# A two-layer graph network: ScalarE fetches one gather in 128 by single rows, and the first layer's edge MLP and histogram move by one supertile

## The edit

The row-fetched places are now m = 7, 11 and 15. At 7 and 15 SyncE fetches as before; at 11 (from the second round on) ScalarE fetches the 128 rows of the eighth block, 8 or 12 in a supertile from m = 12 to m = 9 of the next round, in both layers. The new buffer lies in the memory of `same_sb`, and the mask rows are stored in two rows, so that one DMA loads them where two did. In layer 0 the first half of the next supertile's edge MLP goes to the head of the supertile on TensorE, ScalarE and VectorE, the second half to its end; the histogram's matmuls and its addition run one supertile later. Cut:

```diff
-    X_AT = (U // 2 - 1, U - 1)
+    X_AT = (7, 11, 15)
+    ACT_X = 1
+    ACT_STEPS = {12: (0, 12), 13: (12, 8), 14: (20, 8), 15: (28, 12), 0: (40, 8), 1: (48, 8), 2: (56, 12), 3: (68, 8), 4: (76, 8),
+                 5: (84, 12), 6: (96, 8), 7: (104, 8), 8: (112, 8), 9: (120, 8)}
...
-        got_x = [sq_sb[:, i * J * 2 * D:(i + 1) * J * 2 * D] for i in range(2)]
+        got_x = [sq_sb[:, 0:SC], same_sb[:, 0:2 * SC].bitcast(F32), sq_sb[:, SC:2 * SC]]
...
# GpSimd, gather
+                if m == X_AT[ACT_X] and not since(i, 1):
+                    pool.wait_ge(same_stored, 64)
...
# ScalarE
-                for s in range(2):
-                    act.dma_start(seg_sb[k][s:s + 1, :], same_row[bass.ds(t * SC + s * SEAM, SC)].rearrange("(a n) -> a n", a=1)).then_inc(landed[k], 16)
+                act.dma_start(seg_sb[k][0:2, :], seg_rows[:, bass.ds(t * SC, SC)]).then_inc(landed[k], 16)
+
+            def fetch_rows(t, i, m, table, idx_landed, used, landed):
+
+                target = i + 1 if m >= X_AT[ACT_X] else i
+                if isinstance(i, int) and (target == 0 or target * U + X_AT[ACT_X] >= ST):
+                    return
+                if m == X_AT[ACT_X]:
+                    act.dma_start(row_idx[ACT_X][:, :], hw_src[bass.ds(target * 3 + ACT_X, 1), :]).then_inc(idx_landed[ACT_X], 16)
+                if m not in ACT_STEPS:
+                    return
+                first, n = ACT_STEPS[m]
+                if first == 0:
+                    act.wait_ge(idx_landed[ACT_X], target * 16)
+                    act.nop(nofuse=True)
+                    act.wait_ge(used, t)
+                    act.nop(nofuse=True)
+                _, vals = nc.values_load_multi_w_load_instructions(
+                    row_idx[ACT_X][0:1, first:first + n], engines=[mybir.EngineType.Activation],
+                    min_val=0, max_val=N - 1, skip_runtime_bounds_check_because="an edge's source is a node")
+                for r in range(n):
+                    p = first + r
+                    act.dma_start(got_x[ACT_X][p:p + 1, (HT - 1) * D:HT * D], table[bass.ds(vals[r], 1), :]).then_inc(landed[ACT_X][p * 2 // P], 16)
...
             def layer0(t, u, k, i, m, last=False):
+                if not last:
+                    edge_hid(t + 1)
+                    if within(t + 3):
+                        load_attr(t + 3, 1 - k)
+                fetch_rows(t, i, m, node_table, row_idx_in, xT_done, rows_in)
                 if since(t, 1):
                     rows_copy(t - 1, u + k - 1, 1 - k, back_done, stored, rows_ready)
                     rows_store(t - 1, 1 - k, scan_rows, stored, rows_ready)
...
                 act.dma_start(tile_rows(first_rows, t), zeros[:, :]).then_inc(zeroed, 16)
                 if not last:
-                    edge_mlp(t + 1)
-                    if within(t + 3):
-                        load_attr(t + 3, 1 - k)
+                    edge_out(t + 1)
...
# ScalarE, layer1, at its end
                 act.activation(msg_sb[:, :], bank[5][:, :], ACT.Identity, bias=b2_sb[:, :]).then_inc(m_ready, 1)
+                fetch_rows(t, i, m, node_table1, row1_idx_in, bT_done, rows1_in)
...
# TensorE
             def layer0(t, u, k, i, m, last=False):
+                if not last:
+                    edge_hid(t + 1, u + k, 1 - k)
+                pe.wait_ge(seg_in[k], u * 16 + 16)
+                if since(t, 1):
+                    pe.wait_ge(run_done, t)
+                mask(sel01, 4, k).then_inc(mask_done, 1)
+                if since(t, 1):
+                    histogram(t - 1, HT)
                 gather_done(got_in, got_x_in, rows_in, u, k, i, m)
...
                 transpose_rows(2 + k, gathered(k, m)).then_inc(xT_done, 1)
                 if since(t, 1):
                     back(t - 1, 1 - k, run_done, rows_ready, back_done)
-                pe.wait_ge(seg_in[k], u * 32 + 32)
-                if since(t, 1):
-                    pe.wait_ge(run_done, t)
-                mask(sel01, 4, k).then_inc(mask_done, 1)
                 if not last:
-                    edge_mlp(t + 1, u + k, 1 - k)
-                histogram(t, H_LAST if last else HT)
...
+                    edge_out(t + 1)
...
# VectorE
             def layer0(t, u, k, i, m, last=False):
+                if not last:
+                    edge_hidden(t + 1)
                 dve.wait_ge(xT_done, t + 1)
...
                 V.tensor_tensor_scan(run_sb[k][:, :], bank[4][:, :], msg_sb[:, :], start, ALU.mult, ALU.add).then_inc(run_done, 1)
-                if not last:
-                    edge_hidden(t + 1)
+                if since(t, 1):
+                    add_counts(t - 1)
                 n = H_LAST if last else HT
-                if since(t, 1):
-                    dve.wait_ge(hist_mm, t)
                 one_hot(hot_hi, hi_sb, t, n, NP)
                 one_hot(hot_lo, lo_sb, t, n, NC)
...
```

More of the change, by code:

```diff
@@ L49, in build @@
     FULL, TAIL = ST // U, ST % U
-    X_AT = (U // 2 - 1, U - 1)
+    X_AT = (7, 11, 15)
+    ACT_X = 1
+    ACT_STEPS = {12: (0, 12), 13: (12, 8), 14: (20, 8), 15: (28, 12), 0: (40, 8), 1: (48, 8), 2: (56, 12), 3: (68, 8), 4: (76, 8),
+                 5: (84, 12), 6: (96, 8), 7: (104, 8), 8: (112, 8), 9: (120, 8)}
     PLAIN_ODD = [m for m in range(1, U, 2) if m not in X_AT]
-    assert P % ROWS_PER_LOAD == 0 and TAIL <= X_AT[0] and FULL >= 3
+    assert P % ROWS_PER_LOAD == 0 and TAIL <= X_AT[0] and FULL >= 3 and U == 16 and SE // HC < P - 1
     H_LAST = HC - HT * (ST - 1)
@@ L62, in build @@
     first_rows = nc.dram_tensor("first_rows", (2 * SE + P * NC, D), F32, kind="Internal").ap()
-    same_row = nc.dram_tensor("same_row", (E,), BF16, kind="Internal").ap()
+    seg_rows = nc.dram_tensor("seg_rows", (2, SE), BF16, kind="Internal").ap()
     with ExitStack() as ctx:
@@ L93, in build @@
         prev_sb = sb("prev_sb", [P, 1], I32)
-        same_sb = sb("same_sb", [P, HC], BF16)
+        same_sb = sb("same_sb", [P, HC + HC % 2], BF16)
         hi_sb = sb("hi_sb", [P, HC], BF16)
@@ L139, in build @@
         got_sb = [sb(f"got_sb{i}", [P, J * 2 * D]) for i in range(2)]
-        got_x = [sq_sb[:, i * J * 2 * D:(i + 1) * J * 2 * D] for i in range(2)]
-        row_idx = [sb(f"row_idx{i}", [1, P], I32) for i in range(2)]
+        got_x = [sq_sb[:, 0:SC], same_sb[:, 0:2 * SC].bitcast(F32), sq_sb[:, SC:2 * SC]]
+        row_idx = [sb(f"row_idx{i}", [1, P], I32) for i in range(3)]
         attr_sb = [sb(f"attr_sb{i}", [2 * EA, SC]) for i in range(2)]
@@ L170, in build @@
         zeroed = sem("zeroed")
-        got_x_in, row_idx_in, rows_in = sems("got_x_in"), sems("row_idx_in"), [sems(f"rows_in{b}") for b in range(2)]
+        got_x_in, row_idx_in, rows_in = sems("got_x_in", 3), sems("row_idx_in", 3), [sems(f"rows_in{b}") for b in range(3)]
         hid_lin = sem("hid_lin")
@@ L185, in build @@
         seg1_in, held_rows_in, got1_in, stored1 = sems("seg1_in"), sems("held_rows_in"), sems("got1_in"), sems("stored1")
-        got1_x_in, row1_idx_in, rows1_in = sems("got1_x_in"), sems("row1_idx_in"), [sems(f"rows1_in{b}") for b in range(2)]
+        got1_x_in, row1_idx_in, rows1_in = sems("got1_x_in", 3), sems("row1_idx_in", 3), [sems(f"rows1_in{b}") for b in range(3)]
         m01_done, lim_done, aT_done, aT_ready, held_done = [sem(s) for s in ("m01_done", "lim_done", "aT_done", "aT_ready", "held_done")]
@@ L208, in by_rows @@
         def by_rows(i, m):
-            return m in X_AT and (m == X_AT[1] or since(i, 1))
+            return m in X_AT and (m == X_AT[-1] or since(i, 1))
         def gathered_into(k, m):
@@ L218, in gather_count @@
         def gather_count(u, k, i, m):
-            if m == X_AT[0]:
+            if m in X_AT[:-1]:
                 return i * ((HT - 1) * 16) + HT * 16
-            if m == X_AT[1]:
+            if m == X_AT[-1]:
                 return i * ((HT - 1) * 16) + (HT - 1) * 16
@@ L228, in rows_count @@
         def rows_count(i, m):
-            return i * (P // 2 * 16) + (P // 2 * 16 if m == X_AT[1] else 0)
+            return i * (P // 2 * 16) + (P // 2 * 16 if m == X_AT[-1] else 0)
         def blocks(t, c0, n=CH):
@@ L303, in _ @@
             sp.wait_ge(prep_step, 2)
-            sp.dma_start(same_row.rearrange("(p c) -> p c", p=P), same_sb[:, :]).then_inc(same_stored, 16)
+            p0, r0 = SE // HC, SE % HC
+            p1, r1 = SEAM // HC, HC - SEAM % HC
+            sp.dma_start(seg_rows[0:1, 0:p0 * HC].rearrange("a (p c) -> (a p) c", c=HC), same_sb[0:p0, 0:HC]).then_inc(same_stored, 16)
+            sp.dma_start(seg_rows[0:1, p0 * HC:SE], same_sb[p0:p0 + 1, 0:r0]).then_inc(same_stored, 16)
+            sp.dma_start(seg_rows[1:2, 0:r1], same_sb[p1:p1 + 1, HC - r1:HC]).then_inc(same_stored, 16)
+            sp.dma_start(seg_rows[1:2, r1:SE].rearrange("a (p c) -> (a p) c", c=HC), same_sb[p1 + 1:P, 0:HC]).then_inc(same_stored, 16)
             def fetch_row_idx(i, b, landed):
-                sp.dma_start(row_idx[b][:, :], hw_src[bass.ds(i * 2 + b, 1), :]).then_inc(landed[b], 16)
```

(50 more changed lines are left out.)

## The program it belongs to

```python
# N = 12,500 nodes of 64 features; E = 400,000 edges, sorted by dst
h = maximum(layernorm(x), 0)
# layer 0
x_t = leaky_relu(h @ W1n + b1n, 0.1) @ W2n + b2n                 # per node
e_t = leaky_relu(edge_attr @ W1e + b1e, 0.1) @ W2e + b2e         # per edge, from 32 features
agg = segment_sum(x_t[src] * e_t * dp_scale, dst)
x   = x + layernorm(h + agg * res_w) * gamma + beta
# layer 1
h   = maximum(layernorm(x), 0)
m   = relu(concat([h[dst], h[src] - h[dst]]) @ W1 + b1) @ W2 + b2   # per edge
out = segment_max(m, dst)                                        # 0 where a node has no edge
x   = x + out
```

## Where the time went without the edit

| what | before |
| --- | --- |
| median of 3 runs | 8,309.86 us (8,301.77 to 8,310.14) |
| the profiled execution: its own time, and its span | 8,305.97 us, 8,304.2 us |
| TensorE, matmul | 5,283.9 us busy, 64% |
| VectorE | 3,566.8 us, 43% |
| ScalarE | 1,761.8 us, 21% |
| GpSimd | 6,169.9 us, 74% |
| window 200 to 4,050 us (layer 0) | GpSimd 2,906 us, TensorE 2,877 us, ScalarE 760 us busy |
| window 4,300 to 8,200 us (layer 1) | GpSimd 2,940 us, TensorE 2,214 us, ScalarE 931 us busy |
| granted TensorE clock, mean | 0.553 |

### Its profile

The page is one execution under the profiler, slowest core; times in us unless marked ns, Lnnn a source line. Parts: engine busy times, 40 slices in busy tenths (PEclk is TensorE's granted clock), DMA queues, the critical chain, the costliest instruction groups (busy, mean ns, idle before and its releaser), DMA issues.

```text
span 8304.2 us, 109846 instructions
## 1 busy us (share of the span) xinstructions
PE 5283.9 (64%) x15268; PEld 2641.4 (32%) x15268; DVE 3566.8 (43%) x4606; ACT 1761.8 (21%) x2866; POOL 6169.9 (74%) x6478
## 2 busy tenths in 40 slices
PE   6777777777777777777325555555555555555551
PEld 4333333333333333333212222223232222233220
DVE  5555555555555555555623333333333333333333
ACT  2111111111111111111112222222222222222220
POOL 3777777777777777777777777777777777777776
PEclk9955555555555555555555555555555555555555
DMA  2333333333333333333213333333333333333332
GB/s 81 94 94 93 94 93 94 94 93 94 94 94 94 94 94 94 94 94 94 50 50 81 81 81 81 80 80 81 80 80 82 80 82 80 80 80 80 80 80 51
DMA packets 497589, 700.33 MB, mean 84 GB/s; under 512 B 163754, under 2 KB 165540, under 8 KB 496776
## 3 DMA queue, kind: packets, MB, share of 16 engines
q10 hardware_dynamic: 260202, 463.11, 16.6%
q0 software_dynamic: 206784, 212.16, 14.7%
q1 hardware_dynamic: 30046, 20.29, 0.9%
HBM read 373.79 MB, written 321.17 MB: 84 GB/s over the span
## 4 chain that ended last, share of the span: by engine, by line
POOL 54%; issue 22%; PE 10%; DMA 10%; DVE 3%; ACTq 1%; ACT 1%; POOLq 0%; DVEq 0%; SPq 0%
POOL got_sb L391 47%; DMA got_sb<-node_table,idx_sb 9%; PE psum L657 7%; POOL sq_sb L391 3%; POOL agg_sb L404 1%; POOL agg_sb L419 1%; POOL first_rows L412 1%; DVE msg_sb L905 1%; PE psum L688 1%; DMA sq_sb<-node_table,idx_sb 1%; PE psum L677 1%; PE psum L635 0%; DVE idx_sb L884 0%; DVE hid_sb L832 0%; ACT hid_sb L510 0%
## 5 line engine op out<-in xcount | busy, mean ns | idle before, releaser
L391 POOL DMA_INDIRECT got_sb<-node_table,idx_sb x5488 | 5204.1, 948 | 1798.9 <-issue 1579.7
L657 PE MATMUL psum<-ident,got_sb 128*128 128x128 f32 x2744 | 764.9, 434 | 1715.3 <-DMA got_sb<-node_table,idx_sb 1715.3
L688 PE MATMUL psum<-hid_sb,W2e_sb 128*128 128x512 f32 x782 | 811.5, 1141 | 723.9 <-DVE hid_sb L832 723.9
L657 PEld LDWEIGHTS psum<-ident,got_sb 128*128 128x128 f32 x2744 | 490.7, 217 | 2310.6 <-DMA got_sb<-node_table,idx_sb 2165.1
L1020 DVE TENSOR_TENSOR_SCAN held_sb<-psum,held_sb,eT_sb 128x512 f32<-128x512 f32 x390 | 500.2, 1282 | 1442.0 <-ACT eT_sb L574 1442.0
L657 PE MATMUL psum<-ident,run_sb 128*128 128x128 f32 x3128 | 820.6, 417 | 2.1 <-DVE run_sb L1039 2.1
L391 POOL DMA_INDIRECT sq_sb<-node_table,idx_sb x674 | 636.2, 944 | 205.4 <-issue 196.8
L684 PE MATMUL psum<-attr_sb,W1e_sb 64*128 64x512 f32 x782 | 783.2, 1102 | 0.7 <-DVE agg_sb L840 0.7
L786 PE MATMUL psum<-act_sb,W_sb 128*128 128x512 f32 x782 | 748.5, 1061 | 0.1
L1027 DVE TENSOR_TENSOR hid_sb<-held_sb,psum 128x512 f32<-128x512 f32 x391 | 268.8, 688 | 1108.8 <-PE psum L657 1108.8
L476 ACT ACTIVATE rows_sb<-psum 128x512 f32<-128x512 f32 x782 | 459.9, 588 | 1135.8 <-PE psum L657 1135.8
(11 more groups left out here) (129 smaller groups left out, 4500.9 us busy)
## 6 DMA issues: line engine op xcount, KB each, us to landing
scan_rows<-rows_sb ACTq DMA_DIRECT2D x782, 256.0 KB, 2.1
sq_sb<-node_table SPq DMA_DIRECT2D x12032, 0.2 KB
first_rows<-zeros ACTq DMA_DIRECT2D x391, 256.0 KB
held_in<-first_rows ACTq DMA_DIRECT2D x391, 256.0 KB, 2.8
got_sb<-node_table,idx_sb POOLq DMA_INDIRECT x5488
attr_sb<-in_attr_streams ACTq DMA_DIRECT2D x391, 128.0 KB
seg_sb<-same_row ACTq DMA_DIRECT2D x1564, 1.0 KB
sq_sb<-node_table,idx_sb POOLq DMA_INDIRECT x674, 2.5
```

The lines of the kernel that those rows point to most:

```text
L391: pool.indirect_dma_start(gathered_into(k, m)[:, c * D:(c + 1) * D], None, table, bass.IndirectOffsetOnAxis(ap=idx_sb[k][:, s * J + j:s * ...
L657: last = pe.transpose(bank[b][:, j * P:(j + 1) * P], rows(j), ident[:, :])
L688: pe.matmul(bank[1][:, :], W2e_sb[:, :], hid_sb[:, :], start=True, stop=True).then_inc(e_mm, 1)
```

## Measured

Change in run time: -0.54%.

The changed kernel takes 8,263.93 us (median of 5 runs, 8,258.65 to 8,268.05) against 8,309.64 us for the kernel before (5 runs, 8,301.77 to 8,310.14). The ratio is 0.9946, 95% interval 0.9934 to 0.9958: 45.7 us less. The profiled execution has a span of 8,256.9 us, 47.3 us less than before.

A forecast was written before the change was run, and what follows sets the result against it. The prediction took GpSimd, with its indirect gathers, to bound the kernel: 8,310 us less 57 us for 46 gathers, and a few microseconds back from late supertiles, gave 8,256 us, range 8,246 to 8,306 us.

The forecast's parts named there:

- GpSimd paces the kernel, and 46 gathers are worth 57 us: Both layers: GpSimd's gathers bound the kernel; removing 46, at 1.25 us each, takes 57 us off the path to the end.
- Nothing else holds GpSimd up: Both layers: the saved gathers lie on the path that sets the end, since GpSimd's index copies come earlier than needed.
- late supertiles: A few microseconds of the 57 us saving were expected to be given back by supertiles that run late.
- ScalarE has the room, at 0.46 us a fetch: First layer: 8 or 12 fetches add 3.7 or 5.5 us, bringing ScalarE to 8 to 9.5 us, under GpSimd's 9.8 us.
- The new order keeps the fetches out of TensorE's wait for the edge MLP: First layer: the new order keeps ScalarE's row fetches out of that TensorE wait, 639 us before the change.
- The moved histogram and edge MLP bring next to nothing: First layer: moving them should by itself bring next to nothing, since GpSimd paces this stage.
- The way to the other side, ScalarE at 0.7 us a fetch pacing layer 0: Fetches at 0.7 us, register loads included: ScalarE paces at about 10.2 us a supertile, kernel near 8,360 us; slower given 0.12.

## Review

### Why the prediction was right, and where it was a size off

The forecast was 8,256 us, 8,246 to 8,306 us, from 46 gathers saved at 1.25 us less a few microseconds; measured were 8,263.93 us, where the kernel before took 8,309.64 us. The main cause of the 45.7 us is that GpSimd, whose indirect gathers pace both layers, makes 46 of them fewer (6,116 for 6,162), each 1.25 us from start to start, 57 us in all; some 12 us of that went back, because in layer 0 143 gathers, where it had been 71, were held up by VectorE. (Where the kernel before is given as 8,300.39 us below, the runs were on another chip.)

- **GpSimd paces the kernel, and 46 gathers are worth 57 us:** right. GpSimd's gathers with their gaps took 7,718.7 us before and 7,671.6 us after, 47.1 us less, and the span of the profiled execution fell by 47.3 us. With nothing holding gathers in either kernel, the difference was 59.5 us.
- **Nothing else holds GpSimd up:** this step failed. VectorE's copies of the gathers' indices indeed never held it for more than 0.3 us at a time. But a gather that starts while VectorE runs the edge MLP's leaky ReLU, an instruction with two operands in SBUF, takes up to 0.5 us longer. Before, that cost 17.5 us; in the changed kernel it cost 29.3 us. The prediction had allowed a few microseconds (57 less 54) for late supertiles; it was 12 us (57.6 less 45.7), and from another source. With one operand moved to PSUM no gather was held after the first 20 us of layer 0; the changed kernel then took 8,226.94 us where the kernel before took 8,300.39 us, and the kernel before with the same edit 8,286.46 us.
- **ScalarE has the room, at 0.46 us a fetch:** right. Eight fetches took 3.21 us, 0.40 us each, and one register load of 0.98 us (median) stands before them, so 4.2 us for eight and by estimate 5.8 us for twelve, against the forecast's 3.7 and 5.5 us. ScalarE never set the pace.
- **The new order keeps the fetches out of TensorE's wait for the edge MLP:** true, but it wasn't needed. TensorE's 639 us of waiting there went away, and came back as a wait for the gathered rows. With the fetches alone, in the old order, the kernel took 8,247.30 us, ratio 0.9934 (0.9919 to 0.9949), and TensorE waited 618 us for the leaky ReLU at no cost.
- **The moved histogram and edge MLP bring next to nothing:** right. With the order alone the kernel took 8,304.92 us where the kernel before took 8,300.39 us, ratio 1.0005 (0.9996 to 1.0014).
- **The way to the other side, ScalarE at 0.7 us a fetch pacing layer 0:** it didn't come; the register loads cost 0.98 us per supertile, or 0.12 us a fetch at eight, so 0.52 us a fetch with them. Its price, 10.2 us a supertile and 8,360 us in all, doesn't follow from its own terms either: 4 us of other work and 128 fetches of 0.7 us in a round of 16 make 9.6 us a supertile on average, under the 9.8 us it gave GpSimd, and only the four supertiles with twelve fetches, at 12.4 us, would have gone over it.

What stays open: how much of layer 0's added hold belongs to the moved leaky ReLU and how much to ScalarE's fetches shifting it in time. The kernel before had 17.5 us of stretch, the new order alone 22.6 us, the fetches alone 19.7 us, both 29.3 us; a gather is held only if the two engines' instructions happen to meet, and that place changes with every edit.

### What to carry to other kernels

If one engine paces the kernel, count its instructions: time saved is the number removed times the distance from start to start, 1.25 us and not the 0.94 us of busy time; freeing another engine (here TensorE, 639 us of waits) brought nothing. Before trusting such a sum, look at the minimum, median and maximum of that engine's instructions: a maximum half as long again as the median says that something holds it, and what overlaps the long ones tells what. Beside GpSimd's indirect gathers, give VectorE at most one tensor operand in SBUF: that edit alone brought 13.9 us to the kernel before and, by the ratios 0.9946 and 0.9911, taken on two chips, 0.35% to the changed one. That isn't a full guard: in the first 20 us of layer 0 a gather beside VectorE's instructions with a single tensor operand of 3,125 columns took 2.5 us longer, so look at the durations again after the edit.

### What the runs showed of the hardware that was not expected

- A gather's hold by the leaky ReLU, VectorE's two-operand instruction, went by the gather's beginning alone: it was held if the leaky ReLU was running and had more than some 0.13 us to go when the gather started, and for what was left less 0.13 us; not held, and not holding, if the leaky ReLU started 0.05 to 0.65 us into the gather (it took its usual 0.692 us then). Where the two started within 0.04 us of each other, the gather took its usual time and the leaky ReLU 0.69 to 0.77 us.
- TensorE's granted clock in layer 0 (200 to 4,050 us) rose with the new order from a mean of 0.54 to 0.61, between its levels of 1.2 GHz (0.5) and 2.4 GHz (1.0), and its matmul busy time there fell from 2,877 to 2,438 us. The time did not follow: with the order alone the clock from 200 to 3,900 us was 0.62 and the kernel no faster, and with the fetches alone it was 0.54 and the kernel 53.1 us faster.
- A row fetch with its address from a register cost ScalarE 0.40 us of issue, and a register load from SBUF ahead of a group 0.98 us.
